# Three late tiles in place of two in a fused attention and mixture-of-experts kernel

## The edit

LATE goes from 2 to 3, so SENT goes from 21 to 20. Three tiles' results (20, 21 and 22) stay in `y` and are brought to their tokens by one-hot products; the scatters sent are those of tiles 0 to 19, and the reload waits for these and for three writes of zeros. All loops over `LATE` grow by one, and `late_gates` comes at t == 20 in place of 21.

```diff
 SLOTS = 4
 DW = D + E
-LATE = 2
+LATE = 3
 SENT = T - LATE
```

## The computation

```python
x = x + xattn(layernorm(x), ctx, ctx)            # 4 heads, a global and a local set of scales
xn = layernorm(x)
probs = softmax(xn @ router_w.T)
token_probs, probs_idx = top_k(probs, 2)
gates = sum(token_probs[..., None] * one_hot(probs_idx, 8), axis=-2)
for each expert e:                               # D = 128, F = 512
    h = gelu(xn @ wg[e].T + bg[e]) * (xn @ w1[e].T + b1[e])
    acc = acc + gates[..., e, None] * (h @ w2[e].T + b2[e])
x = x + acc
```

## Baseline

| what | before |
|---|---|
| time, median of three | 113.73 us |
| the profiled execution's own time | 114.04 us |
| its span in the trace | 112.3 us |
| PE busy | 103.5 us (92%) |
| DVE busy | 92.3 us (82%) |
| ACT busy | 60.5 us (54%) |
| POOL busy | 60.2 us (54%) |
| chain that ended last | PE 71%, DVE 16%, DMA 5% |

### Profiler output for the unedited kernel

The page is one execution under the profiler, slowest core; times in us unless marked ns, Lnnn a source line. Parts: engine busy times, 40 slices in busy tenths (PEclk is TensorE's granted clock), DMA queues, the critical chain, the costliest instruction groups (busy, mean ns, idle before and its releaser), DMA issues.

```text
span 112.3 us, 2707 instructions
## 1 busy us (share of the span) xinstructions
PE 103.5 (92%) x886; PEld 90.0 (80%) x886; DVE 92.3 (82%) x307; ACT 60.5 (54%) x165; POOL 60.2 (54%) x76
## 2 busy tenths in 40 slices
PE   6979997996989599999999999999999999988990
PEld 2335845982537599999999999999999999987990
DVE  5788996649896898999999999899999999968580
ACT  0519625569606656666666666666666666550541
POOL 7870000047007773778777777777777777730000
DMA  2999999950501121021112122122113331113824
GB/s 67 274 346 419 425 415 425 417 243 5 198 6 25 53 48 29 23 54 48 51 48 54 48 48 48 51 54 48 48 48 48 54 51 47 47 50 66 290 70 140
DMA packets 6992, 13.84 MB, mean 123 GB/s; under 512 B 1137, under 2 KB 4338, under 8 KB 6978
## 3 DMA queue, kind: packets, MB, share of 16 engines
q1 hardware_dynamic: 4016, 9.50, 22.7%
q0 software_dynamic: 1440, 3.04, 11.3%
q10 hardware_dynamic: 1522, 1.12, 3.4%
HBM read 11.08 MB, written 2.59 MB: 122 GB/s over the span
## 4 chain that ended last, share of the span: by engine, by line
PE 71%; DVE 16%; DMA 5%; issue 3%; ACT 1%; DVEq 1%; SPq 1%
PE ps L996 19%; PE ps L984 18%; PE ps L980 17%; DMA cc<-ctxn 5%; PE ps L906 3%; PE ps L1016 3%; PE ps L855 3%; PE ps L967 2%; PE ps L1032 2%; PE ps L920 2%; DVE pick L730 1%; DVE lane_lhs L682 1%; DVE ws L756 1%; DVE s L597 1%; PE ps L913 1%
## 5 line engine op out<-in xcount | busy, mean ns | idle before, releaser
L469 ACT ACTIVATE act<-ps,ws 128x128 f32<-128x128 f32 x92 | 33.8, 368 | 24.0 <-PE ps L980 20.4
L984 PE MATMUL ps<-xT,ws 128*128 128x128 f32 x184 | 35.9, 277 | 1.5 <-DVE hT L809 1.5
L809 DVE SCALAR_TENSOR_TENSOR hT<-ps,ws,act 128x128 f32<-128x128 f32 x92 | 31.2, 350 | 6.1 <-ACT act L469 0.9
L980 PE MATMUL ps<-xT,ws 128*128 128x128 f32 x184 | 35.6, 275 | 0.2 <-ACT xT L450 0.2
L354 POOL DMA_INDIRECT xg<-tokens_dram,src_i x22 | 23.3, 1061 | 13.0 <-DVE src_i L746 6.6
L359 POOL DMA_INDIRECT results_dram<-y,dst_i x21 | 24.8, 1183 | 8.9 <-issue 5.5
L984 PEld LDWEIGHTS ps<-xT,ws 128*128 128x128 f32 x184 | 27.9, 192 | 2.1 <-DVE hT L809 2.1
L980 PEld LDWEIGHTS ps<-xT,ws 128*128 128x128 f32 x184 | 27.9, 192 | 0.6 <-issue 0.6
L996 PE MATMUL ps<-ws,hT 128*128 128x128 f32 x184 | 24.4, 276 | 0.4 <-DVE y L776 0.4
L756 DVE COPY ws<-w_all 128x1672 f32 x22 | 22.8, 1035 | 0.9 <-DVE expert_i L752 0.9
L996 PEld LDWEIGHTS ps<-ws,hT 128*128 128x128 f32 x184 | 22.4, 192 | 0.6 <-DVE y L776 0.6
(11 more groups left out here) (156 smaller groups left out, 107.0 us busy)
## 6 DMA issues: line engine op xcount, KB each, us to landing
w_all<-wpack SPq DMA_DIRECT2D x8, 836.0 KB, 13.5
tokens_dram<-xn SPq DMA_DIRECT2D x2, 272.0 KB, 2.2
cc<-ctxn SPq DMA_DIRECT2D x2, 256.0 KB, 5.8
cc<-ctxT SPq DMA_DIRECT2D x1, 512.0 KB, 6.7
cc<-results_dram SPq DMA_DIRECT2D x2, 256.0 KB, 4.7
cc<-results_dram ACTq DMA_DIRECT2D x2, 256.0 KB, 5.0
xg<-tokens_dram,src_i POOLq DMA_INDIRECT x22, 2.9
results_dram<-y,dst_i POOLq DMA_INDIRECT x21, 2.5
```

What stands on the lines that cost most here:

```text
L469: sc.activation(act[:, t % 2, c, :], gate_of(FC * t + c), ACT.Gelu, bias=ws[:, t % SLOTS, 2 * F + c:2 * F + c + 1]).then_inc(act_done, 1)
L809: v.scalar_tensor_tensor(out=hT[:, t % 2, c, :], in0=up_of(FC * t + c), scalar=ws[:, t % SLOTS, 2 * F + FC + c:2 * F + FC + c + 1], in1=ac ...
L980: pe.matmul(gate_of(k), ws[:, w, c * P:(c + 1) * P], xT[:, q, :], start=True, stop=True).then_inc(gate_ps, 1)
L984: pe.matmul(up_of(k), ws[:, w, F + c * P:F + (c + 1) * P], xT[:, q, :], start=True, stop=True).then_inc(up_ps, 1)
```

## Expected

The prediction took TensorE's chain of products to bound the end: 1.8 us of added products, 0.5 idle and 0.4 for the gates made 2.7, cut to 2.6 for overlap, giving 116.3 us, 8 times in 10 between 115.4 and 117.0.

## Timing with the edit

Change in run time: +1.9%.

| what | after | before, same chip |
|---|---|---|
| time, median | 115.66 us | 113.62 us |
| ratio, 95% interval | 1.0188 (1.0166 to 1.021) | |
| profiled execution's own time | 115.71 us | 114.04 us |
| its span | 114.0 us | 112.3 us |
| PE busy | 104.5 us | 103.5 us |

The kernel is 2.04 us slower. The prediction was 116.3 us, between 115.4 and 117.0 us.

The account below looks back on a forecast made before the run.

Parts of the forecast that it names:

- The prediction said 1.8 us: At the very end on TensorE, a third late tile adds 16 matmuls behind the last down product: 1.8 us more.
- the reload of the scattered results was not on the chain: At the end, results have landed when the gated products ask for them; an earlier reload saves nothing on the chain.
- The case that it put against itself: If the reload sets the gated products' start, it comes about 2.8 us forward and hides the added products: 113.3 us.
- 0.5 us for the last tile's late result: One more late one-hot on VectorE delays the last tile's y; TensorE, with only seven products, idles about 0.5 us.
- The gates' move: Late gates go one tile earlier, behind the staging copy; tile 21 stops, tile 22's stall goes: 0.4 us net loss.
- a stop of about 1.4: In tile 21, TensorE is stopped about 1.4 us by the late gates moved behind the staging copy.
- the 1.5 us assumed: Length of the late gates on VectorE with a reduction and a product more: some 1.5 us.
- what it had taken off for an overlap: In the sum of added times, a little may overlap, so 2.7 us slower became 2.6 us.

## Review

### Why the prediction was right, and which terms were off

The change keeps the results of three of 23 tiles on chip in place of two, brings them to their tokens with one-hot products, and lets the reload of the other results start one tile earlier. It took the kernel from 113.62 to 115.66 us (ratio 1.0188, 1.0166 to 1.021).

**Main cause.** TensorE's work behind the last tile's down product, the last product of the tiles' own work, sets the end, and the third late tile adds eight fp32 products of 128x128 to it. The one-hot products take 5.36 us in the chain in place of 3.57 (+1.79 us), with no wait ahead of or behind them. Eight extra products added alone to the kernel before, with no third gate and no third one-hot, took it from 113.60 to 115.46 us, +1.86 us: nine tenths of the loss. The prediction said 1.8 us, from the duration of sixteen matmul records in the kernel before, and that step was right.

**The other side of the trade was worth nothing.** The prediction said that the reload of the scattered results was not on the chain. Right: with the reload one tile earlier and the one-hot products left as before, the kernel took 113.5 us beside 113.6 (ratio 1.0004, 0.9982 to 1.0025); with everything of the change but the earlier reload it took 115.7 us, as the change. The case that it put against itself, that the early reload hides the new products (113.3 us), is refuted by both. The first late tiles did buy something: with one late tile in place of two the kernel took 115.19 us, because the chain then ran through the last store to DRAM (2.54 us in DMA) and the reload (5.37 us) behind it, and TensorE stood 2.78 us for the reload. At two, that wait has gone, and the third tile costs its products.

With one late tile the chain goes through a store and a reload in a row, two DMAs. The Trainium skill, page "DMA: Bandwidth & Descriptors", section "Anatomy of one DMA — SWDGE (gpsimd) path", gives about 2.0 us fixed for one such DMA plus its bytes at 436 GB/s; for a store of 128 x 128 fp32 (64 KB) that makes an estimate of 2.15 us. The trace of the kernel with one late tile has 2.54 us for this store, 0.39 us more than the estimate, and the measurement stands.

**A term too much: 0.5 us for the last tile's late result.** The prediction had TensorE stand idle, since VectorE makes a third one-hot ahead of the last tile's result `y`, and TensorE "has only seven products to do before it needs it". The delay is real: the last `y` starts at 104.11 us in place of 103.50, although the last down product ends at 103.24 in place of 103.35. But the wait did not come. The step that failed is the length of the seven products. The prediction gives none; its 0.5 us comes out if seven products are seven records of 0.11 us, about 0.8 us. Each product is recorded as two matmuls of 0.11 us, so seven last 7 x 3.57 / 16 = 1.56 us. They run until 103.24 + 1.56 = 104.80 us, and the `y` is complete at 104.39. The measured size of this term is 0. The added products had been counted rightly (16 records for one tile). The one-hots are not far from mattering: without the third tile's products on TensorE, but with its one-hots, the kernel took 114.4 us; TensorE did wait for the second one-hot there and lost 0.55 us, which the third tile's products cover in the change.

**The gates' move: 0.4 us forecast, 0.30 measured.** VectorE makes the gates of the late tiles in one block in the loop, and the change moves that block one tile earlier. The mechanism was as said, the sizes inside it too large. Behind a staging copy of 1.02 us (the copy of a later tile's weights), the gates held VectorE's `hT` of tile 21, for which TensorE waits, and tile 22's first product came 0.91 us later (the prediction said a stop of about 1.4); tile 22 then lost its own stop and gave back 0.61. With the gates put back one tile later and the rest of the change kept, the stretch from tile 21's first product to the end of the last down product was 7.62 us, 7.67 before and 7.97 in the change. That kernel took 115.32 us beside the change's 115.66, a difference that the times alone hardly show, as their intervals against before overlap (1.0121 to 1.017 and 1.0166 to 1.021). The block was shorter than the 1.5 us assumed: from the first sum to the next `hT` it is 1.03 us with three tiles (96.20 to 97.23 in the chain) and was 1.25 us with two, as an idle stretch of 0.41 us which stood inside it before is not there. The prediction did not foresee that, so the nearness of 0.30 to 0.4 is in part luck.

**Sum.** 1.79 + 0.30 = 2.09 us against 2.04 measured. The forecast of 2.6 us was too high by about the 0.5 us of the term that was not there; the 0.1 us by which it had the gates' move too large is what it had taken off for an overlap.

### What to carry to other kernels

A buffer against latency is worth taking only up to the point at which the wait it hides has gone; look first whether the wait is still in the chain (here it had gone at two tiles), since otherwise a further step pays its price on the engine that sets the end and saves nothing. When a queue of products is set against a delay, take the length of the products from one row of known count, and check how many records one product leaves. And a run that takes work away can uncover a wait which that work was covering: add the same work alone to the kernel before as well (here +1.86 us, against 1.26 us by taking it away), and look in the trace for the wait where the two differ.

### What the runs showed of the hardware

In the kernel before, VectorE stood idle for no reason that the profile shows between two small instructions of the gates' block (L788 and L790):

```profile
99.22 0.06 DVEq L790
99.28 0.41 issue
99.69 0.09 DVE late_gate L790
```

In the changed kernel, where this source is the same but makes three sums and three gates, the same place has 0.05 us:

```profile
96.66 0.06 DVEq L790
96.71 0.05 issue
96.76 0.09 DVE late_gate L790
```

The gap of 0.41 us came back at the same place in both other kernels that had two late tiles, the one with the early reload alone and the one with the extra products alone. With three late tiles it was absent there, also with the gates back in tile 21's step (0.05 us). So it goes with the program and not with chance; no run isolated what it is.

The reload's four DMAs of 256 KB landed 3.3 to 4.2 us after their issue in the two runs in which ScalarE issued its pair 0.8 us after SyncE (the change, and the change without the third tile's products), and 4.0 to 5.7 us in the six in which both issued at the same time. Whether the spacing does it was not tested.
